# A mixture-of-experts layer computed by its chosen pairs instead of by all experts, in a four-layer network on one core

**Trace summary.** One profiled execution on the slowest core, in us unless ns is written; L12 is line 12 of the kernel. 1 busy time (PEld: TensorE's weight loads), 2 busy tenths in 40 slices (PEclk: granted clock), 3 DMA queues, 4 the chain that ended last, 5 costly groups with the idle time before them and its releaser, 6 DMA issues. The chain is left out here.

```text
span 1163.9 us, 14272 instructions
## 1 busy us (share of the span) xinstructions
PE 990.9 (85%) x5133; PEld 795.6 (68%) x5133; DVE 672.4 (58%) x1105; ACT 354.6 (30%) x541; POOL 353.8 (30%) x244
## 2 busy tenths in 40 slices
PE   2999999868779999999788995967726869999996
PEld 2677787658568899998667894755615656566664
DVE  4466666545385556655634888968677853222221
ACT  2234443222522333333223442334313432222121
POOL 2577776400122222222100220153235310512222
PEclk9899999969889999999878996969956988999999
DMA  3111120001111111110081001000010019622220
GB/s 113 72 39 39 38 77 0 1 1 35 45 46 46 46 45 45 45 45 18 2 256 61 29 1 33 1 1 1 0 41 1 1 53 399 245 63 42 40 34 10
DMA packets 21473, 61.40 MB, mean 53 GB/s; under 512 B 4401, under 2 KB 12866, under 8 KB 19074
## 3 DMA queue, kind: packets, MB, share of 16 engines
q1 hardware_dynamic: 17346, 56.55, 14.3%
q0 software_dynamic: 4080, 4.22, 2.2%
HBM read 55.50 MB, written 9.21 MB: 56 GB/s over the span
## 5 line engine op out<-in xcount | busy, mean ns | idle before, releaser
L914 DVE SCALAR_TENSOR_TENSOR ffn_HF<-ffn_U,ffn_BIAS,ffn_HG 128x512 f32<-128x512 f32 x54 | 40.4, 750 | 82.5 <-ACT ffn_HG L797 82.4
L87 PE MATMUL ffn_DN<-ffn_WDS_hi,ffn_HS_hi 128*128 128x256 f32 x288 | 83.6, 290 | 3.9 <-DVE ffn_HS_lo L922 3.3
L797 ACT ACTIVATE ffn_HG<-ffn_G,ffn_UB 128x512 f32<-128x512 f32 x54 | 37.1, 690 | 160.5 <-PE ffn_U L89 160.1
L2160 PE MATMUL ffn_GU<-ffn_W,ffn_XTB 128*128 x184 | 85.0, 605 | 0.1
L88 PE MATMUL ffn_DN<-ffn_WDS_lo,ffn_HS_hi 128*128 128x256 f32 x288 | 83.3, 289 | 0.0
L89 PE MATMUL ffn_DN<-ffn_WDS_hi,ffn_HS_lo 128*128 128x256 f32 x288 | 83.2, 289 | 0.0
L767 POOL TENSOR_TENSOR ffn_WDS_lo<-ffn_WD,ffn_WDS_hi 128x1024 fp32r<-128x1024 f32 x9 | 22.1, 2461 | 200.2 <-ACT ffn_WDS_hi L787 200.2
L929 DVE SCALAR_TENSOR_TENSOR X<-ffn_DN,ffn_CG,X 128x256 f32<-128x256 f32 x144 | 67.3, 480 | 20.6 <-PE ffn_DN L89 12.5
L1980 POOL DMA_INDIRECT out_x<-ffn_YB,ffn_XB x23 | 35.9, 1560 | 113.7 <-DVE ffn_YB L2109 111.7
L464 DVE TENSOR_TENSOR attn_RP<-attn_QB,attn_COS 96x1024 f32<-96x1024 f32 x32 | 39.0, 1218 | 51.3 <-PE attn_QB L89 51.2
L2098 DVE COPY ffn_XTB<-ffn_XP 128x256 f32<-128x256 f32 x23 | 9.8, 425 | 88.0 <-PE ffn_XP L2169 88.0
(11 more groups left out here) (432 smaller groups left out, 2759.6 us busy)
## 6 DMA issues: line engine op xcount, KB each, us to landing
ffn_W<-in_f_w SPq DMA_DIRECT2D x9, 1536.0 KB, 27.9
attn_W<-in_L_pairs SPq DMA_DIRECT2D x8, 1088.0 KB, 5.0
ffn_WU<-in_f_up SPq DMA_DIRECT2D x9, 768.0 KB, 4.2
ffn_WD<-in_f_down SPq DMA_DIRECT2D x9, 512.0 KB, 3.5
expert_rows<-in_rows_empty SPq DMA_DIRECT2D x1, 2967.0 KB, 14.4
ffn_XB<-expert_rows SPq DMA_DIRECT2D x23, 129.0 KB, 2.1
ffn_STAGE<-in_f_w SPq DMA_DIRECT2D x1, 2048.0 KB, 8.2
ffn_STAGE<-in_L_pairs SPq DMA_DIRECT2D x2, 768.0 KB, 7.3
```

The costliest lines, as they stand in the source:

```text
L87: pe.matmul(out, a[0], b[0], start=first, stop=False)
L797: act.activation(HG[:, k % 2, :], G[:, k % 2, :], ACT.Silu, bias=bias).then_inc(silu_done, 1)
L914: dve.scalar_tensor_tensor(out=HF[:, k % 2, :], in0=U[:, k % 2, :], scalar=BIAS[:, bass.ds(e * (2 * NC) + 2 * m + 1, 1)], in1=HG[:, k % 2, ...
L2160: last = pe.matmul(GU[:, m, :], x, weights(e, k * 2 * HID3 + m * HID3, HID3), start=k == 0, stop=k == KD - 1)
```

**Old kernel.**

| What | us |
|---|---|
| median of three runs | 1162.2 |
| profiled execution, its own time | 1165.65 |
| profiled execution, span of the trace | 1163.9 |
| TensorE busy in the span | 990.9 (85%) |
| VectorE busy | 672.4 (58%) |
| ScalarE busy | 354.6 (30%) |
| GpSimd busy | 353.8 (30%) |
| TensorE busy in 360 to 560 us (middle of `experts`) | 200.00 of 200.00, clock 1.00 |
| TensorE busy in 581 to 600 us (start of the fold) | 14.02 of 19.00, clock 0.64 |

**Reference program.**

```python
# layer 0, feed-forward; xf = layernorm(x), 1024 x 256
probs = softmax(xf @ gate_w.T)                     # 16 experts
_, idx = top_k(probs + gate_b, 6)
weights = take_along_axis(probs, idx, axis=1)
cw = einsum('tk,tke->te', weights, one_hot(idx, 16))
for e in range(16):
    h = silu(xf @ w1[e].T + b1[e]) * (xf @ w3[e].T + b3[e])   # hidden 176
    y += cw[:, e, None] * (h @ w2[e].T + b2[e])
z = silu(xf @ ws1.T + bs1) * (xf @ ws3.T + bs3) @ ws2.T + bs2 # hidden 352
x = x + tanh(g_ffn[0]) * (y + z)
# layer 1, attention: its weight products (w_kc_q . W_qr, w_kc_kv . Wo, Wq ...)
# do not depend on x and are folded into one matrix per head first
```

**Patch.**

`experts` and its inputs go. In its place `routed_many` computes the router, runs the shared expert on 8 tiles, builds meanwhile the list of tokens of each expert with comparisons on VectorE and small matmuls, and then runs 63 tiles of 128 rows, one expert each: GpSimd gathers the rows from HBM, TensorE turns them, multiplies up in plain fp32, turns the hidden rows, multiplies down, ScalarE weighs the result into one of 23 places, and GpSimd adds it with an accumulating indirect DMA to one of two sums in HBM. Of these 63 additions 46 are issued in this stage and 17 at the start of `latent_chain`. That stage then loads both sums back, adds them, measures and normalises X after its four rounds; its first round's weights are loaded during the stage before. Empty rows of layer 3 and the sums are written during layer 0's attention. The diff, cut to its core:

```diff
+E0, TOP0, HID0 = 16, 6, 176
+TILES0 = B * S * TOP0 // P + E0 - 1
+ROW0 = D + E0
+UP0 = KD * 2 * HID0
+WIDTH0 = UP0 + 2 * D
+SHARED0 = 2 * UP0 + 3 * D
...
+                        sp.dma_start(DR["rows3"][:, :], A["rows_empty"]).then_inc(scratch_set, 16)
+                        sp.dma_start(DR["sum_b"][:, :], A["zeros"]).then_inc(scratch_set, 16)
+                        sp.dma_start(DR["rows0"][B * S:B * S + 1, :], A["zero_row"]).then_inc(scratch_set, 16)
...
-        def experts(tag, gate, NE, NC, E, TOP, biased):
...
-        def latent_chain(GS, Y, W):
+        def latent_chain(GS, Y, W, stage_in, scatter, scattered):
...
-                            for c, rows, cols in SECTIONS:
+                            for c, rows, cols in SECTIONS if g > 0 else ():
                                 if g >= 2:
                                     sp.wait_ge((kr_ps, bt_ps, y_ps)[c], g - 1)
                                 sp.dma_start(W2[g % 2][0:rows, :, cols], A["L1_pairs"][2 * g:2 * g + 2, 0:rows, cols].rearrange("a p n -> p a n")).then_inc(w_in[c][g % 2], 16)
+                        for i in range(2):
+                            sp.wait_ge(sums_done[i], 16 * ((TILES0 + 1 - i) // 2))
+                        for i, (dst, src) in enumerate(((X, "sum_a"), (XN, "sum_b"))):
+                            sp.dma_start(dst[:, :, :], DR[src].rearrange("(t p) d -> p t d", p=P)).then_inc(taken[i], 16)

                     @block.gpsimd
                     def _(pool):
                         pool.memset(AF[:, :, :, :].rearrange("p a j n -> p (a j n)"), 0.0).then_inc(padded, 1)
                         pool.tensor_tensor(KVF[:, :], KV[0][0:DC, :].bitcast(F32), KV[1][0:DC, :].bitcast(F32), ALU.add).then_inc(kv_whole, 1)
+                        for i in range(scattered, TILES0):
+                            scatter(pool, i)
+                        for i in range(2):
+                            pool.wait_ge(taken[i], 16)
+                        for t in range(T):
+                            pool.tensor_tensor(X[:, t, :], X[:, t, :], XN[:, t, :], ALU.add).then_inc(whole, 1)

...
+                        act.wait_ge(measured, T)
+                        nrm["deviation"](act)
+                        nrm["scalar"](act)
...
+                                for t in (2 * h, 2 * h + 1) if g == ROUNDS - 1 else ():
+                                    dve.wait_ge(whole, t + 1)
+                                    measure(dve, stats, t).then_inc(measured, 1)
+                        nrm["vector"](dve)
+                        nrm["vector_low"](dve)
...
+                            if g == 0:
+                                pe.wait_ge(stage_in, 48)
+                            else:
+                                pe.wait_ge(w_in[0][g % 2], loads)
...
-                            if g == NORM_AFTER:
-                                pe.wait_ge(g_lo, 4 * g + 4)
-                                nrm["tensor"](pe)
+                        pe.wait_ge(g_lo, 4 * ROUNDS)
+                        nrm["tensor"](pe)
...
-                        sp.dma_start(rows_dram[:, :], A["rows_empty"]).then_inc(xs_set, 16)
...
+        def routed_many(gate, STAGE, MARKED, YB, IDX, stage_in):
+            E, NT, NB, NY, HID, ROW = E0, TILES0, 12, 23, HID0, ROW0
+            ITEMS = T + NT
+            IN_STAGE = 46
+            WS = STAGE[:, 0:SHARED0]
+            XTF = STAGE[:, F_END:F_END + KD * B * S].rearrange("p (k n) -> p k n", k=KD)
+            OHA = MARKED[:, :].bitcast(BF16).rearrange("p (t q e) -> p t q e", t=5, e=E)
+            XB = MARKED[:, 0:NB * ROW].rearrange("p (i n) -> p i n", i=NB)
+            def result(i):
+                place = i % NY
+                if place < 8:
+                    return XN[:, place, :]
+                if place < 15:
+                    return MARKED[:, NB * ROW + (place - 8) * D:NB * ROW + (place - 7) * D]
+                return YB[:, place - 15, :]
+            def scatter(pool, i):
+                if i >= 2:
+                    pool.wait_ge(sums_done[i % 2], 16 * (i // 2))
+                pool.indirect_dma_start(DR["sum_b" if i % 2 else "sum_a"][:, :], bass.IndirectOffsetOnAxis(ap=IDX[:, i:i + 1], axis=0),
+                                        result(i), None, bounds_check=B * S - 1, oob_is_err=False, compute_op=ALU.add).then_inc(sums_done[i % 2], 16)
...
+                MARK_AT = {1: (0, 1, 2), 2: (3, 4, 5), 3: (6, 7)}
+                LIST_AT = {2: (0, 1, 2), 3: (3, 4, 5), 4: (6, 7)}
...
+                        sp.dma_start(WS, A["f0_shared"]).then_inc(shared_in, 16)
+                        sp.wait_ge(scratch_set, 48)
+                        sp.wait_ge(xn_ready, T)
+                        sp.dma_start(DR["rows0"][0:B * S, 0:D].rearrange("(t p) d -> p t d", p=P), XN[:, :, :]).then_inc(rows_out, 16)
+                        sp.dma_start(BIAS[:, :], A["f0_bias"]).then_inc(bias_in, 16)
+                        for e in range(E):
+                            sp.dma_start(W[:, e, :], A["f0_w"][e]).then_inc(w_in, 16)
+                        sp.wait_ge(weights_ready, 1)
+                        sp.dma_start(DR["rows0"][0:B * S, D:ROW].rearrange("(t p) d -> p t d", p=P), CW[:, :, :]).then_inc(weights_out, 16)
+                        sp.wait_ge(shared_added, T)
+                        sp.dma_start(DR["sum_a"].rearrange("(t p) d -> p t d", p=P), X[:, :, :]).then_inc(base_out, 16)
+                        for rows, cols in ((ROT, slice(F_QR, F_WQ)), (P, slice(F_WQ, F_CK)), (P, slice(F_CK, F_END))):
+                            sp.dma_start(STAGE[:, :].rearrange("p (a n) -> p a n", a=2)[0:rows, :, cols], A["L1_pairs"][0:2, 0:rows, cols].rearrange("a p n -> p a n")).then_inc(stage_in, 16)
...
+                        def gather(i):
+                            if i >= NB:
+                                pool.wait_ge(y_ready, i - NB + 1)
+                                pool.wait_ge(x_turned, i - NB + 1)
+                            pool.indirect_dma_start(XB[:, i % NB, :], None, DR["rows0"][:, :], bass.IndirectOffsetOnAxis(ap=IDX[:, i:i + 1], axis=0)).then_inc(rows_in[i % NB], 16)
+                        pool.wait_ge(rows_out, 16)
+                        pool.wait_ge(weights_out, 16)
+                        pool.wait_ge(idx_ready, 1)
+                        AHEAD = NB - 4
+                        for i in range(AHEAD):
+                            gather(i)
+                        pool.wait_ge(base_out, 16)
+                        added = 0
+                        for i in range(NT):
+                            if i + AHEAD < NT:
+                                gather(i + AHEAD)
+                            if (i % 3 < 2 or i + AHEAD >= NT) and added < IN_STAGE:
+                                pool.wait_ge(y_ready, added + 1)
+                                scatter(pool, added)
+                                added += 1
+                        for i in range(added, IN_STAGE):
+                            pool.wait_ge(y_ready, i + 1)
+                            scatter(pool, i)
...
+                        def silu(n):
+                            if n < T:
+                                act.wait_ge(up_done, n + 1)
+                            else:
+                                act.wait_ge(biased, n - T + 1)
+                            if n >= 2:
+                                act.wait_ge(h_full, n - 1)
+                            src = GU[:, 0, 0:2 * HID] if n < T else GB[:, n % 2, 0:HID]
+                            act.activation(HG[:, n % 2, 0:hidden(n)], src, ACT.Silu).then_inc(silu_done, 1)
+                        def h_copy(n):
+                            act.wait_ge(h_turned, n + 1)
+                            if n >= 2:
+                                act.wait_ge(down_done, n - 1)
+                            width = P * len(chunks(n))
+                            act.activation(HT[:, n % 2, 0:width], HP[:, 0:width], ACT.Copy).then_inc(h_out, 1)
+                        def weigh(n, e):
+                            i = n - T
+                            act.wait_ge(down_done, n + 1)
+                            if i == 0:
+                                act.wait_ge(rows_out, 16)
+                                act.wait_ge(xt_turned, 4)
+                                act.wait_ge(listed, T)
+                                bs_split.wait(act)
+                            if i >= NY:
+                                act.wait_ge(sums_done[(i - NY) % 2], 16 * ((i - NY) // 2 + 1))
+                            act.activation(result(i), DN[:, n % 2, 0:D], ACT.Copy, scale=XB[:, i % NB, bass.ds(D + e, 1)]).then_inc(y_ready, 1)
+                        for n in range(ITEMS + 2):
+                            if n < ITEMS:
+                                silu(n)
+                            if 1 <= n <= ITEMS:
+                                h_copy(n - 1)
+                            if n - 2 == T:
+                                act.wait_ge(owners_out, 1)
```

(177 more changed lines are left out.)

650 lines of the change are left out of this document (282 added, 368 removed).

**Estimate beforehand.** TensorE was taken to bound the expert layer: 73 us ahead, 195 us of tiles and 4 us drain make 272 us, 24 less; 10 given back in the fold leave 14 gained: 1148 us, range 1115 to 1182.

**Effect.** Run time went down by 2.8%.

The changed kernel takes 1131.0 us (median of four runs, 1128.72 to 1131.9) where the kernel before took 1162.0 us beside it: ratio 0.972, 95% interval 0.9697 to 0.9743, 31 us faster. The profiled execution has a span of 1128.3 us.

What follows compares the result with a forecast made beforehand.

Steps and rivals of the forecast that it cites:

- TensorE bounds the layer before and after: Expert layer of layer 0: TensorE sets the time; a routed tile costs it 2.8 us, priced from layer 3's rows.
- Gaps of waits make it 3.1 us: Routed tiles: waits lengthen each tile from 2.8 to 3.1 us, so 63 tiles take 195 us.
- 73 us up to the first routed tile: Start of the expert layer: normalisation, router, lists and eight shared tiles take 73 us, with VectorE's list work between.
- The fold grows by 10 us: Behind the experts: 17 additions (36 us), then loading, summing, measuring and normalising X take about 64 us, 10 more than before.
- GpSimd should just keep up: Expert layer: GpSimd needs at most 1.56 us per gather or addition, 170 us in the stage, so it keeps up.
- The way to the other side: a pace of 3.7 us from GpSimd or from the path bias addition, copy, next up product: Routed tiles: either sets 3.7 us per tile, 38 us more in all, time 1186 us; chance of slower 0.26.
- The fold's first round no longer waits for weights: Start of the fold: its first round has no wait for weights, yet the stage still takes 10 us more.

**Why the forecast had the right direction and half the size.**

The main cause of the gain: the expert layer needs 253 us instead of 296.5 us, because TensorE, which was busy without a gap in the middle of the dense experts and is again in the tiles (181.69 of 182.00 us), has less to do: 241.1 us of work in the layer instead of 272.3. The other 12.3 us of the 43.5 are idle time of TensorE that went, in the layer's start and end. The dense layer ran 18 experts' products over all 1024 tokens in three fp32r passes; the new one runs 63 tiles of 128 rows in plain fp32 at 2.88 us each, 181 us, behind 67 us of router, lists and shared tiles. That the pace is TensorE's was tested: with two more TensorE instructions per tile it rose to 3.30 us and the kernel took 1156.2 us instead of 1131.0. Of the 43.5 us gained in the stage, 15.2 are given back behind it. There the fold of layer 1's weights runs, and X, the residual, waits for the last of the additions with which GpSimd sums the experts' rows in HBM: with the 17 late additions left out the kernel took 1113.3 us. The forecast was 1148 us, a gain of 14; measured were 31.

The step that failed is a term of the sum: gaps of waits between the tiles, 14 us, which the trace doesn't have. The time up to the first tile was 6 us too long and the growth of the fold 5 us too short. Together that is a gain of 29 us; the remaining 2 lie within the interval of the measured times.

Step by step:

- *TensorE bounds the layer before and after.* Right within the tiles. The price taken from layer 3's rows, 2.8 us of TensorE per tile, came close to the 2.88 measured, but partly by luck. By the same measure a tile of the new kernel has 1.45 us of up product, 1.22 of down product and 0.76 of turning rows, where the forecast had 1.27, 0.95 and 0.60. That adds up to 3.43 us, since the busy times of neighbouring lines overlap: too low a price per instruction and an overlap that was not taken off made up for each other.
- *Gaps of waits make it 3.1 us.* This is the term that failed. There were no gaps: the up product waited 0.1 us in 62 tiles together. 0.22 us too much in each of 63 tiles are 14 us. The estimate had no row behind it; in layer 3, before the change, up and down products had been idle for 0.1 and 0.8 us in all.
- *73 us up to the first routed tile.* Its first up product starts at 348.5 us, 67 us after the layer's start: 6 us too much. VectorE made the lists while TensorE ran the shared tiles.
- *The fold grows by 10 us.* It grew by 15, and the term was mis-sized the other way. The 17 additions beside the fold took from 535.7 to 580.7 us, 45 us instead of the 36 that were estimated: while the fold's weights were loading (DMA share 0.88 from 537 to 565 us) they waited up to 5.2 us for an earlier one, and once the share was 0.03 they followed each other every 1.87 us.
- *GpSimd should just keep up.* True among the tiles: a gather every 1.27 us and an addition every 1.87 us make 166 us for 63 and 46 of them, near the 170 of the forecast. But its order of gathers and additions runs on through the fold, and what waits for its end is X; the sum had that only as the 36 us above. With the second chunk of the down product left out, the tiles ended 10 us earlier and the kernel took 1128.7 us, 2.3 less and as much as the fastest run of the change as it is. With the 17 late additions left out, it gained 17.7 us; then the fold's own products end the stage, so leaving more of them out would not be worth much more. With six of them moved among the tiles, where GpSimd had idle time, it gained 6.7 us and left nothing out (1124.3 us).
- *The way to the other side: a pace of 3.7 us from GpSimd or from the path bias addition, copy, next up product.* It didn't come, but both floors are near. That path alone takes 2.69 us, 0.19 us below TensorE, as was seen when TensorE's work was cut. And GpSimd with one gather and one addition per tile takes 3.10 us: with all 63 additions among the tiles the kernel took 1141.2 us. So issuing 17 of the additions beside the fold is worth about 10 us. There they took 42.3 us from the first to the last: 16 steps of 1.87 us make 30 of it, and waits for earlier additions to the two sums most of the rest. Whether more than two sums would shorten those waits was not tried.
- *The fold's first round no longer waits for weights.* True (when it loads them itself, its first copy comes 14 us later), but the fold's products are not what the stage ends with; they were done 7.5 us before the last addition had landed. With those weights loaded in the fold again the kernel took 1136.4 us, about 5 us more, though the intervals of the two overlap. In its trace the additions waited 19.6 us for earlier ones instead of 13.7, beside weight loads that came later.

On these additions, the page "DMA: Bandwidth & Descriptors" of the Trainium skill, section "Anatomy of one DMA — SWDGE (gpsimd) path", gives about 2.0 us plus the bytes at 436 GB/s for a DMA issued from GpSimd, most of it the wait until the write is confirmed; for 128 KB an estimate from it is 2.3 us. The trace has 2.7 us at the least, 3.8 us in the median and 7.9 us at the most from issue to landing for the additions to the first sum, so the floor roughly agrees and the spread does not. Section "Queues, rings and completion order" of the same page of the Trainium skill says that a DMA engine takes turns between the queues it has work for, packet by packet; that the additions waited up to 5.2 us while the fold's weights were loading (DMA share 0.88) agrees with it.

What stays open: 2.8 us ahead of the expert layer and 3.6 us at the start of layer 3 differ between the two profiled executions. Ahead of the expert layer the traces of the changed kernel and its variants themselves spread over 2.9 us (280.0 to 282.9 us, against 283.8 before). In layer 3 the same 32 small products took 6.8 us before and 4.0 us after; the granted clock in that stretch was 0.50 before, the lower of its two levels (1.2 of 2.4 GHz), and 0.68 after, a mean of both, and TensorE had stood idle for 5.8 us ahead of it in both. Why the clock differed there was not tried; the medians differ by 31.0 us where the two traces differ by 35.6.

**What to carry to other kernels.**

When a layer is replaced, price the new one by rows of a stage in the same kernel that already works that way, and don't add gaps that those rows don't show. Busy times of lines overlap, so check a sum of them against that stage's own pace per tile. Then look past the stage for the engine that is still working when it ends: here a side engine's in-order queue set the end of the next stage, and freeing the bottleneck engine by 10 us bought at most 2 us while moving six of the side engine's instructions into its idle time bought 7. When a sum is built up in HBM by DMAs and read back, its load, the work on it and the normalisation stand in a row behind the last addition, so the last addition's time is the number to forecast, together with the time at which the stage's other work would end without it.

**What the runs showed of the hardware that was not expected.**

- An accumulating indirect DMA of 128 rows of 1 KB takes GpSimd 1.56 us and the next follows after 1.87 us; a gather of 128 rows takes 0.98 us and the next follows after about 1.27 us. Landing of the additions to the first sum varies from 2.7 to 7.9 us: the median is 3.8 us among the tiles, 5.9 us while the fold's weights load (533 to 560 us) and 2.7 us once they are in (560 to 582 us).
- A line's busy time is not what one more instruction of it costs. The down products show 74.6/244 = 0.31 us each in the tiles, but two more per tile lengthened the tile by 0.42 us, 0.21 each, where the row of the added ones shows 36.5/122 = 0.30.
